# Layer 0's seven matmuls in one place of the tile, in a three-layer interaction network

### What does this kernel compute?

```python
def _cin_forward(x, ws, bs):
    b, m, D = x.shape                       # 1024, 39, 16
    prev = x
    logit = []
    for k in range(len(ws)):                # 3 layers of 128 units
        h = prev.shape[1]
        z = jnp.einsum('bmd,bhd->bdmh', x, prev).reshape(b, D, m * h)
        t = jnp.einsum('bdc,co->bdo', z, ws[k]) + bs[k]
        t = jnp.transpose(t, (0, 2, 1))
        norm = jnp.sqrt(jnp.sum(t * t, axis=(-2, -1), keepdims=True))
        t = t / norm
        logit.append(t)
        prev = t
    return jnp.sum(jnp.concatenate(logit, axis=1), axis=-1)
```

### Which lines change?

All seven layer 0 matmuls of the next tile are issued behind group 13, in a row; group 14 and then its transposes follow. The first tile keeps its own list of places, and the last has none, so 30 tiles change. What each matmul computes and waits for stays as it was.

```diff
-LAYER0_AT = [10, 11, 12, 14, 15, 17, 19]
+LAYER0_AT = [13] * 7
...
-                        layer0_at = FIRST_LAYER0_AT if first else LAYER0_AT
-                        if n in layer0_at and not last:
-                            layer0(i + 1, layer0_at.index(n))
+                        for j, at in enumerate(FIRST_LAYER0_AT if first else LAYER0_AT):
+                            if n == at and not last:
+                                layer0(i + 1, j)
```

### What does the profiler show before the change?

The page is one execution under the profiler, slowest core; times in us unless marked ns, Lnnn a source line. Parts: engine busy times, 40 slices in busy tenths (PEclk is TensorE's granted clock), DMA queues, the critical chain, the costliest instruction groups (busy, mean ns, idle before and its releaser), DMA issues. The chain is left out here.

```text
span 1984.5 us, 34317 instructions
## 1 busy us (share of the span) xinstructions
PE 1969.5 (99%) x8538; PEld 1558.5 (79%) x8538; DVE 1729.0 (87%) x5951; ACT 1540.7 (78%) x5286; POOL 1636.7 (82%) x998
## 2 busy tenths in 40 slices
PE   9999999999999999999999999999999999999997
PEld 5877778877788777887777887778877788777786
DVE  7988889888898888998888988889888899888898
ACT  6877778777788777787777877778877788777786
POOL 6888888888887888888888888888788888888887
PEclk9999999999999999999999999999999999999999
DMA  8221102121022220122111222102222012210000
GB/s 216 42 42 40 29 17 42 43 41 39 6 43 42 40 42 14 32 42 42 40 26 19 43 42 40 39 7 42 42 41 42 11 34 43 43 40 5 4 5 2
DMA packets 57690, 72.69 MB, mean 37 GB/s; under 512 B 18134, under 2 KB 27975, under 8 KB 57491
## 3 DMA queue, kind: packets, MB, share of 16 engines
q1 hardware_dynamic: 56031, 70.04, 16.9%
q10 hardware_dynamic: 1460, 0.46, 0.1%
HBM read 68.91 MB, written 1.57 MB: 36 GB/s over the span
## 5 line engine op out<-in xcount | busy, mean ns | idle before, releaser
L478 ACT ACTIVATE products<-inner,xrow 128x128 f32<-128x128 f32 x4985 | 1420.0, 371 | 400.9 <-PE inner L843 396.4
L684 DVE SCALAR_TENSOR_TENSOR part<-inner,xrow,part 128x128 f32<-128x128 f32 x4608 | 1303.0, 347 | 174.4 <-PE inner L843 163.5
L841 PE MATMUL inner<-wh,ph 128*128 128x512 f32 (+1 forms) x2560 | 1089.3, 426 | 1.5 <-ACT ph L463 1.3
L385 POOL TENSOR_TENSOR wide<-wide,products 128x1024 f32<-128x1024 f32 x383 | 887.0, 2316 | 193.0 <-ACT products L478 183.4
L843 PE MATMUL inner<-wh,pl 128*128 128x512 f32 (+1 forms) x2560 | 987.1, 386 | 0.0
L842 PE MATMUL inner<-wl,ph 128*128 128x512 f32 (+1 forms) x2560 | 987.0, 386 | 0.0
L841 PEld LDWEIGHTS inner<-wh,ph 128*128 128x128 f32 x2560 | 480.9, 188 | 143.2 <-DVE part L684 37.6
L842 PEld LDWEIGHTS inner<-wl,ph 128*128 128x128 f32 x2560 | 481.8, 188 | 133.2 <-issue 52.0
L843 PEld LDWEIGHTS inner<-wh,pl 128*128 128x128 f32 x2560 | 480.5, 188 | 93.0
L385 POOL TENSOR_TENSOR wide<-products 128x1024 f32<-128x1024 f32 x128 | 306.6, 2396 | 102.1 <-ACT products L478 102.0
L786 PE MATMUL acc<-x,w0s 117*128 117x512 f32 (+1 forms) x448 | 228.0, 592 | 0.2 <-DVE w0s L649 0.2
(11 more groups left out here) (48 smaller groups left out, 561.3 us busy)
## 6 DMA issues: line engine op xcount, KB each, us to landing
x<-x SPq DMA_DIRECT2D x62, 546.0 KB
x<-x SPq DMA_DIRECT2D x31, 468.0 KB
xa<-x SPq DMA_DIRECT2D x96, 78.0 KB
xrow<-xr SPq DMA_DIRECT2D x64, 78.0 KB, 3.7
ws<-w SPq DMA_DIRECT2D x8, 512.0 KB, 10.3
out<-outb SPq DMA_DIRECT2D x96, 16.0 KB, 1.4
ws<-w SPq DMA_DIRECT2D x2, 448.0 KB, 12.0
x<-x SPq DMA_DIRECT2D x2, 234.0 KB
```

The source lines that it names most:

```text
L385: nc.gpsimd.tensor_tensor(wide[:, 0:n], before, product_pair(v, q)[:, 0:n], ALU.add).then_inc(adds, 1)
L478: ins = nc.scalar.activation(products[:, n % PRODUCT_SLOTS, cols], inner[POOL][n % ODD_SLOTS][:, cols], ACT.Copy, scale=xrow[layer - 1][:, ...
L684: ins = nc.vector.scalar_tensor_tensor(to, source, scalar, sum_, ALU.mult, ALU.add)
L841: nc.tensor.matmul(to, ph[k][:, rows], high, start=True, stop=False)
```

### What were the times without the change?

| | before |
|---|---|
| time, median of 3 runs | 1988.78 us |
| the profiled execution: time, span | 1986.35 us, 1984.5 us |
| TensorE (PE) matmuls busy | 1969.5 us, 99% |
| VectorE (DVE) busy | 1729.0 us, 87% |
| ScalarE (ACT) busy | 1540.7 us, 78% |
| GpSimd (POOL) busy | 1636.7 us, 82% |
| L786, layer 0's matmuls | x448, 228.0 us busy, mean 592 ns |
| L841, L842, L843, the three matmuls of a half group | x2560 each, 1089.3, 987.0, 987.1 us busy |
| mean granted TensorE clock | 0.998 |

### Faster or slower?

New time over old: 1.0018, so close to no change.

| | before | after |
|---|---|---|
| time, median of 15 runs each | 1989.41 us | 1993.36 us |
| lowest to highest | 1986.67 to 1991.39 | 1991.38 to 1994.86 |
| the profiled execution: time, span | 1986.35, 1984.5 us | 1992.93, 1991.1 us |
| one middle tile, mean of 30 | 61.11 us | 61.32 us |

The ratio of the times is 1.0018, 95% interval 1.0011 to 1.0025: some 3.6 us slower (2.2 to 5.0).

What follows compares the result with a forecast made beforehand. The prediction took TensorE's stream of matmuls to bound the middle tiles. A 7.8 us wait at group 11 less 4.5 us saved by bunching gave 3.3 us more, 1992.0 us, range 1983 to 2000.

Steps and rivals of the forecast that it cites:

- bound by TensorE's stream: Middle tiles: TensorE's matmuls are busy 99% of the span, so only shortening that stream or making it wait counts.
- Group 11 would have to wait: End of chunk pair 0: without the layer 0 matmul, group 11's weight load waits 0.26 us, 7.8 us over 30 tiles.
- The other way out that was named: VectorE enters the next tile earlier, group 11 does not wait: 1984.3 us; chance of faster by over 0.2% was 0.24.
- Seven matmuls in a row would save 0.15 us per tile: Behind group 13: fourteen passes in a row take 6.05 us against 6.2 for seven insertions, saving 4.5 us over 30 tiles.
- The 0.89 us: Forecast cost of one spread layer 0 matmul: 2.25 us between pairs less 1.36 us for a group alone.
- harmless dry stretch: Behind group 13: VectorE, ScalarE and GpSimd run dry for some 5 us, with no loss expected.
- Group 10, the first group of the pair, already waits for VectorE: Kernel before: group 10's weight load goes at 1014.23 after 0.20 us idle, behind group 7's multiply-add ending near 1014.11.

### Why the prediction came out right

The change made the kernel 3.6 us slower (ratio 1.0018, 1.0011 to 1.0025; medians 1989.41 and 1993.36 us), where 3.3 us more, 1992.0 us, was forecast. The main cause of the outcome is a wait of TensorE for VectorE at group 11, the second group of chunk pair 1: 0.18 us in each of 30 tiles, 5.4 us. The layer 0 matmul that used to stand in front of it had filled that time. With a single layer 0 matmul put back behind group 10, in front of that wait, the kernel took 1987.68 us; with all seven left together behind group 13 and a column sum of VectorE (0.69 us) moved from pair 0 to the end of group 13, so that VectorE is in time for group 11, 1987.40. In the second the distance from group 10 to group 11 fell from 1.571 to 1.390 us.

- The kernel is bound by TensorE's stream, and a change counts only where it shortens the stream or stops it: right. The matmuls' busy share is 99% before and after, the loss included: the busy time rose from 1969.5 to 1975.5 us with the wait inside it, and only the weight loads' idle time (0.33 us) and the distance of the matmuls' starts (1.571 against 1.390 us) show it. The Trainium skill says in Perfetto Trace Analysis, in the note at its head, that matmul busy time is a bad metric for judging how close a kernel is to its roofline, because matmuls are pipelined. The trace agrees, in that this share did not tell a stream with the wait from one without.
- Group 11 would have to wait, because the layer 0 matmul that had covered VectorE's lateness was gone: right, and named from rows of before. The forecast was 0.26 us per tile; the stream lost 0.18. The idle time of the weight load is 0.33, but a load that comes a little late costs the matmul behind it less than that. So this term was too large by 0.08 us, 2.4 us in all. The other way out that was named, VectorE coming early enough for group 11 not to wait, happened in none of the 30 tiles.
- Seven matmuls in a row would save 0.15 us per tile, 4.5 us in all: the right sign and more than twice too much. Two kernels alike but for the places (the column sum moved in both, and no wait at group 11 in either) differ by 0.07 us per tile, 2.1 us. The seven in a row cost 6.02 us against a forecast of 6.05. It was the price of a spread matmul that was read too high. (Also, seven times 0.89 is 6.23, not 6.2; unrounded, the forecast saving would have been 0.18 us, 5.4 in all, further off.) The 0.89 us came from taking an undisturbed group's 1.36 us off the 2.25 between two of them. But a group behind a pair's start takes 1.37 to 1.39 us without any insertion, and the same seven, spread, cost 0.87 each (with the column sum moved, pairs 1 and 2 take 19.733 + 14.056 us spread, against 19.635 + 14.087 us together, less the 6.023 us of the seven in a row, and the difference goes by seven).
- The two errors have opposite signs and nearly cancel: forecast 7.8 - 4.5 = 3.3 us, found 5.4 - 2.1 = 3.3 us. That the sum came out so close is luck in part; the wait, the saving and the harmless dry stretch were each forecast with the right sign.
- VectorE, ScalarE and GpSimd would run dry for some 5 us and lose nothing by it: right. VectorE sat 5.75 us idle in one piece, ScalarE 6.47 and GpSimd 4.34 in one middle tile. With the column sum moved, the kernel with all seven together has 5.55 us of the same drought, and it is faster than the kernel before (ratio 0.9988, 0.9979 to 0.9997) and, per tile, faster than the kernel with the seven spread and the same sum moved (61.059 against 61.128 us).
- Group 10, the first group of the pair, already waits for VectorE in the kernel before: right, and it is unchanged by the change. Its weight load has 0.18 to 0.25 us of idle time in 29 of 30 tiles and 0.47 to 0.50 in the last one, and yet it goes 0.114 to 0.117 us behind VectorE's multiply-add of group 7 in all 30 tiles of all six traces of this study. The trace puts the load's idle time down to "issue".

What the sum did not have is 0.08 us per tile, 2.4 us in all, by which the two groups behind each pair's transposes (5 and 6, 15 and 16 and so on) are slower in both profiled executions of the changed kernel; its cause was not found. With it the trace of the changed kernel is 0.208 x 30 = 6.2 us longer than that of the kernel before, above the 2.2 to 5.0 us that the times allow. The start of the program, which alone makes some 3.3 us between executions (last section), can account for a part of this. The mean granted clock of an execution went with its start in the six traces (0.998 with an early one, 0.996 or 0.997 with a late one), and taken by it, the changed kernel's medians are 1991.75 us at 0.998 (6 runs) and 1994.53 at 0.996 (3), those of the kernel before, timed with the experiments, 1986.81 and 1990.40 (8 runs each). By these it is 4.1 to 4.9 us slower, between the 3.3 of the two terms and the 6.2 of the traces. How much of the 2.4 us the timed executions have stays open.

### What carries over to other kernels?

Before moving work out of a saturated engine's stream, ask what each piece covers where it stands: a matmul that no one waits for may be hiding another engine's lateness, and then its place is worth more than the switch it costs. When several such pieces are put together, leave one in front of the spot where a buffer comes free late. Moving the late engine's own work out of the way served as well here (1987.40 against 1987.68 us). An engine off the critical path could run dry for 5.5 us here at no cost; what counted was only whether it was late at the next buffer.

### What did the runs show of the hardware?

A layer 0 matmul in fp32 is two passes 0.43 us apart, against 0.23 us for the 512-column matmuls of the other layers, whose operands are float32r. Changing back and forth cost next to nothing: 0.870 us for one that stands alone, 0.860 for one in a row of seven. A weight load with 0.33 us of idle time ahead of it, where 0.04 is usual, cost the matmuls behind it 0.18 us.

The start of the program differs between executions by more than the change: the first transposes (L811) begin at 48.68, 48.99 and 49.15 us in three traces and at 52.12 to 52.42 in the three others, and in the three late ones the mean granted clock of the first 30 us is 0.89 instead of 1.00: from some 9 to 16 us it is 0.50, the lower level of 1.2 GHz, and otherwise 1.00. Ahead of the fall TensorE had run the filling matmuls (L869) and begun the first tile's shifts (L864), at 6.1 to 6.4 us in these three and at 5.6 to 5.7 in the others. The middle tiles, 61.1 to 61.3 us each, nearly all repeat to 0.04 us within a trace. For a change of 0.2% in the middle, the tile's time in the trace shows where a loss lies better than a handful of timed runs; but as the 6.2 us above show, it is one execution and not the time.
